# Attention between two feed-forward layers: query and key parts in 32-row float32r tiles, masks split between TensorE and GpSimd

**Trace summary.** One profiled execution on the slowest core, in us unless ns is written; L12 is line 12 of the kernel. 1 busy time (PEld: TensorE's weight loads), 2 busy tenths in 40 slices (PEclk: granted clock), 3 DMA queues, 4 the chain that ended last, 5 costly groups with the idle time before them and its releaser, 6 DMA issues. The chain is left out here.

```text
span 1077.7 us, 18448 instructions
## 1 busy us (share of the span) xinstructions
PE 942.1 (87%) x6627; PEld 679.6 (63%) x6627; DVE 714.8 (66%) x1423; ACT 580.9 (54%) x959; POOL 383.7 (36%) x366
## 2 busy tenths in 40 slices
PE   3999898799953769999989999999699989959998
PEld 2667688699732445555555555554366668959985
DVE  5437686488496887787777887682243685738856
ACT  3444256477313447867666767747344433637742
POOL 2200377677312106161515341000130007767760
PEclk9999999799985789999999999999889989979999
DMA  7150222231320000000000000000113223222118
GB/s 208 40 176 5 87 75 55 68 100 39 109 72 1 1 1 1 2 1 2 3 3 2 2 2 2 2 2 2 50 40 114 71 42 99 55 61 87 59 40 237
DMA packets 79756, 54.40 MB, mean 50 GB/s; under 512 B 13360, under 2 KB 72368, under 8 KB 79408
## 3 DMA queue, kind: packets, MB, share of 16 engines
q1 hardware_dynamic: 73072, 41.25, 13.0%
q0 software_dynamic: 5120, 10.82, 3.4%
q10 hardware_dynamic: 1472, 1.12, 0.4%
HBM read 32.85 MB, written 20.19 MB: 49 GB/s over the span
## 5 line engine op out<-in xcount | busy, mean ns | idle before, releaser
L756 DVE TENSOR_TENSOR h<-ps,silu 128x512 f32<-128x512 f32 (+1 forms) x256 | 150.7, 589 | 202.5 <-ACT silu L486 199.3
L486 ACT ACTIVATE silu<-ps 128x512 f32<-128x512 f32 (+1 forms) x256 | 132.7, 518 | 279.7 <-PE ps L913 279.3
L1371 DVE TENSOR_REDUCE a_negm<-ps 128x1 bf16<-128x384 f32 (+3 forms) x352 | 217.8, 641 | 67.8 <-PE ps L1465 65.1
L1276 ACT ACTIVATE a_pm<-ps 128x1024 f32<-128x1024 f32 x160 | 164.1, 1028 | 78.1 <-PE ps L1486 76.4
L1463 PE MATMUL ps<-a_kt,a_qt 128*128 128x384 bf16 (+3 forms) x512 | 138.1, 312 | 18.0 <-DVE a_negm L1371 16.1
L1484 PE MATMUL ps<-a_qt,a_kt 128*128 128x384 bf16 (+3 forms) x512 | 116.7, 302 | 8.6 <-DMA a_qt<-a_nmt 4.7
L763 DVE TENSOR_TENSOR h_lo<-h,h_hi 128x320 fp32r<-128x320 f32 (+1 forms) x176 | 114.6, 651 | 0.0
L1463 PEld LDWEIGHTS ps<-a_kt,a_qt 128*128 128x128 bf16 x512 | 51.3, 101 | 95.3 <-DVE a_negm L1371 64.8
L913 PE MATMUL ps<-xgthi,whi 128*128 128x320 f32 x256 | 82.0, 320 | 23.9 <-POOL wlo L409 23.9
L1465 PE MATMUL ps<-mask_qk,ident_b 128*128 128x128 bf16 x512 | 100.6, 226 | 0.0
L1500 PE MATMUL ps<-a_pm,a_v 128*32 128x512 f32 (+3 forms) x1024 | 95.5, 444 | 1.1 <-ACT a_yt L1264 1.1
(11 more groups left out here) (236 smaller groups left out, 1949.2 us busy)
## 6 DMA issues: line engine op xcount, KB each, us to landing
routed_rows<-zero SPq DMA_DIRECT2D x16, 512.0 KB, 5.9
first<-routed_rows SPq DMA_DIRECT2D x20, 256.0 KB, 4.9
xn_rows<-xn SPq DMA_DIRECT2D x16, 256.0 KB, 2.4
wraw<-rg SPq DMA_DIRECT2D x16, 256.0 KB, 2.6
wraw<-ru SPq DMA_DIRECT2D x16, 256.0 KB, 3.0
wraw<-rd SPq DMA_DIRECT2D x16, 256.0 KB, 3.7
wraw<-routed_rows SPq DMA_DIRECT2D x12, 256.0 KB, 4.6
x<-x_in SPq DMA_DIRECT2D x4, 512.0 KB, 9.7
```

The lines of the kernel that those rows point to most:

```text
L486: act.activation(s_[:, n % 2, 0:width(n)], ps[:, 2 * (n % 2), 0:width(n)], ACT.Silu).then_inc(S["silu_made"], 1)
L756: dve.tensor_tensor(h_[:, n % SPLITS, 0:w], ps[:, 2 * (n % 2) + 1, 0:w], s_[:, n % 2, 0:w], ALU.mult)\
L1276: act.activation(pm[j % 2][:, c, :], ps[:, bank:bank + 2, :].rearrange("p b c -> p (b c)"), ACT.Exp, scale=SC).then_inc(A["exp_made"], 1)
L1371: dve.tensor_reduce(negm[:, t, h:h + w], src, AX, ALU.max, negate=True).then_inc(A["m_reduced"], 1)
```

**Starting point.**

| | before |
|---|---|
| median of three runs | 1077.91 us (1077.47 to 1078.0) |
| the profiled execution | 1079.55 us, span 1077.7 us |
| mean granted TensorE clock | 0.943 |
| TensorE busy | 942.1 us (87%), 6627 products |
| VectorE busy | 714.8 us (66%) |
| ScalarE busy | 580.9 us (54%) |
| GpSimd busy | 383.7 us (36%) |

**Computes.**

```python
q = qkv[..., :q_size].reshape(bsz, seqlen, 16, 8)          # 16 query heads of 8
k = qkv[..., q_size:q_size + kv_size].reshape(bsz, seqlen, 4, 8)   # 4 key heads, each for 4 query heads
q, k = (rms_norm(q), rms_norm(k))
q = apply_rotary_emb(q, cos, sin) * q_gain[None, None, :, None]
k = apply_rotary_emb(k, cos, sin)
scores = einsum('bqhd,bkhd->bhqk', q, repeat(k, 4, axis=2)) / sqrt(8)
probs = softmax(where(causal, scores, -inf))
y = einsum('bhqk,bkhd->bqhd', probs, vr).reshape(bsz, seqlen, dim)
x = x + ternary_linear(rms_norm(y), w_proj)
```

**Patch.**

- Queries and keys are split into two float32r parts instead of three bf16 parts, stacked into 32 rows (high, high, low against high, low, high, then the row for the maxima). The four key heads lie in the four groups of 32 rows of one tile, and a set of scores takes one query head of each key head. Neighbouring score products take different groups of rows and different banks.
- The mask products of the score pass are gone. GpSimd writes zeros over the masked exponentials of the diagonal blocks (five `affine_select` a set, four sets a batch), and the products with the values wait for that. The maxima keep their mask products, on the full array.
- A set has six slots instead of five: four of 1024 columns and two of 512.
- Maxima, and the DMA that places them, go by half batches (24 reductions a half). The first batch's first maxima start 14 slots ahead of its scores; two maxima a slot follow. Each batch is prepared one batch ahead, in fixed slots; the loop over batches is written out.
- The rotation of all batches but the first, the normalising of x and the last step of the reciprocal root go from VectorE to GpSimd; the root itself is taken as exp(-0.5 ln) on ScalarE instead of a power on GpSimd.

```diff
-                MAX = [(t, h, n, P * (t + 1)) for g in range(GROUPS) for t, n in enumerate((4, 2, 1, 1))
-                       for h in range(REP * g, REP * (g + 1), n)]
+                SETS, HALVES = REP, 2
+                grp = lambda g: slice(RG * g, RG * (g + 1))
+                MAX = [(3, g, i, 1) for i in range(2) for g in range(NKV)] + [(2, g, i, 1) for i in range(2) for g in range(NKV)] +\
+                      [(1, g, 0, 2) for g in range(NKV)] + [(0, g, 0, 2) for g in range(NKV)]
                 NM = len(MAX)
+                NALL = HALVES * BATCH * NM
                 SCORES = [
                     [(0, 0, 0), (1, 0, 512)], [(2, 0, 0), (3, 0, 512)],
-                    [(0, 1, 0), (0, 3, 384), (1, 1, 512), (1, 3, 896)], [(2, 1, 0), (2, 3, 384), (3, 1, 512), (3, 3, 896)],
-                    [(0, 2, 0), (1, 2, 256), (2, 2, 512), (3, 2, 768)],
+                    [(0, 3, 0), (1, 3, 512), (0, 1, 128), (1, 1, 640)], [(2, 3, 0), (3, 3, 512), (2, 1, 128), (3, 1, 640)],
+                    [(0, 2, 0), (1, 2, 512)], [(2, 2, 0), (3, 2, 512)],
                 ]
                 NS = len(SCORES)
-                WHERE = {(r, k): (c, o) for c, lot in enumerate(SCORES) for r, k, o in lot}
-                KEY_ORDER = (0, 1, 3, 2)
+                NSEL = 5
+                KEPT = {(r, k): (c, o) for c, lot in enumerate(SCORES[:4]) for r, k, o in lot}
+                KEPT.update({(r, 2): (4, 256 * r) for r in range(NKV)})
+                KEY_ORDER, KEY_MASKS = (0, 1, 3, 2), (2, 4, 4, 5)
+                LEAD = 14
+                SLOTS = 2 * SETS * BATCH * NS // 2
+                PERIOD = SETS * NS
+                PREPARE = {
+                    0: [("norm_x",)], 2: [("turn_x",)], 3: [("project", 0)], 4: [("project", 1)], 5: [("keep_v",), ("square",)],
+                    6: [("mean_square",)], 7: [("norm",)], 8: [("rotate", 0)], 9: [("rotate", 1)], 10: [("rotate", 2), ("rotate", 3)],
+                    11: [("rotate", 4)], 12: [("high_q", 0), ("high_q", 1), ("stack_k",)], 13: [("low_q",)], 15: [("turn_k",)],
+                    16: [("turn_q", 0)], 17: [("turn_q", 1)], 18: [("turn_q", 2)], 20: [("turn_q", 3)],
+                }
...
                 def order():
...
+                    jobs = [(job[0], 0, *job[1:]) for u in sorted(PREPARE) for job in PREPARE[u] if job not in (("keep_v",), ("turn_q", 2), ("turn_q", 3))]
+                    for at in range(-LEAD, SLOTS + PERIOD):
+                        q, c = divmod(at, NS)
+                        if at == -LEAD + 1:
+                            jobs += [("keep_v", 0), ("turn_q", 0, 2), ("turn_q", 0, 3)]
+                        if (at + 2) % (2 * NS) == 0 and 0 <= (at + 2) // (2 * NS) < HALVES * BATCH:
+                            jobs.append(("place", (at + 2) // (2 * NS)))
+                        if 0 <= at < SLOTS:
+                            jobs.append(("scores", q, c))
+                        for m in (2 * (at + LEAD), 2 * (at + LEAD) + 1):
+                            if m < NALL:
+                                jobs.append(("maximum", m))
+                        if 1 <= q <= SETS * BATCH and c < TPB:
+                            jobs.append(("values", q - 1, c))
+                            if c == TPB - 1:
+                                jobs.append(("keep_o", q - 1))
+                        if 1 <= q <= SETS * BATCH and c == NS - 1:
+                            jobs.append(("turn_y", q - 1))
+                        for name, slot in (("turn_out", PERIOD + 7), ("add_out", PERIOD + 9)):
+                            b, rest = divmod(at - slot, PERIOD)
+                            if rest == 0 and 0 <= b < BATCH:
+                                jobs.append((name, b))
+                        b, u = divmod(at + LEAD, PERIOD)
+                        if b + 1 < BATCH:
+                            jobs += [(job[0], b + 1, *job[1:]) for job in PREPARE.get(u, [])]
                     return jobs
...
+                def rotate(eng, mine, b, n):
...
+                            eng.wait_ge(A["rotated"], 1)
+                        qk = qkv[:, :, 0:HK * HD].rearrange("p t (h d) -> p t h d", d=HD)
+                        mine.link(eng.tensor_tensor(nrm[:], qk, bcast(rs[:], HD), ALU.mult))
+                    elif n == 1:
+                        mine.done(eng.tensor_tensor(rc[:], nrm[:], cos, ALU.mult))
...
+                        eng.tensor_tensor(rot[:], rc[:], rsn[:], ALU.add).then_inc(A["rotated"], 1)
...
-                        def norm(b, p):
-                            if late(b, EARLY):
-                                pool.wait_ge(A["ms_made"], b + 1)
-                                mine.link(pool.tensor_tensor(ms[:, 2, :], ms[:, 1, :], neg_half[:, 0:TPB * HK], ALU.pow))
...
+                        def norm(b):
+                            pool.wait_ge(A["roots_made"], b + 1)
+                            mine.link(refine(mine, pool, ms[:, 2, :], ms[:, 1, :], ms[:, 0, :]))
+                            if b == 1:
+                                pool.wait_ge(A["rotated"], 1)
+                            pool.tensor_tensor(rs[:], ms[:, 2, :].rearrange("p (t h) -> p t h", h=HK),
+                                               bcast_at(gain20[:], 1, TPB), ALU.mult).then_inc(A["rs_made"], 1)
...
+                        def rotate_(b, n):
+                            if b > 0:
+                                rotate(pool, mine, b, n)
+                        def stack_k(b):
+                            pool.wait_ge(A["rotated"], b + 1)
+                            if b > 0:
+                                pool.wait_ge(A["k_turned"], b)
+                            mine.link(pool.tensor_copy(kn[:, :, :, 0:HD], rot[:, :, NH:HK, :]))
+                            pool.tensor_copy(kn[:, :, :, 2 * HD:3 * HD], rot[:, :, NH:HK, :])
+                            pool.tensor_tensor(kn[:, :, :, HD:2 * HD], rot[:, :, NH:HK, :], kn[:, :, :, 0:HD], ALU.subtract)\
+                                .then_inc(A["kn_made"], 1)
+                        def scores(q, c):
+                            if c == NS - 2:
+                                return
+                            pool.wait_ge(A["exp_made"], NS * q + c + 1)
+                            at = pm[q % 2][:, min(c, NS - 2), :]
+                            if c < 2:
+                                diag, pattern = at.rearrange("p (r q) -> p r q", r=2)[:, :, 0:P], [[0, 2], [1, P]]
+                            elif c == NS - 1:
+                                diag, pattern = at.rearrange("p (r q) -> p r q", r=NKV)[:, :, 0:P], [[0, NKV], [1, P]]
+                            else:
+                                diag, pattern = at.rearrange("p (r k q) -> p r k q", r=2, q=P)[:, :, 0:2, :], [[0, 2], [0, 2], [1, P]]
+                            pool.affine_select(out=diag, in_=diag, pattern=pattern, base=0, channel_multiplier=-1,
+                                               compare_op=ALU.is_ge, fill=0.0).then_inc(A["masked"], 1)
...
+                        def high_q(b, n):
+                            act.wait_ge(A["rotated"], b + 1)
+                            if b > 0:
+                                act.wait_ge(A["q_turned"], SETS * b)
+                            act.copy(qn[:, :, :, n * HD:(n + 1) * HD], rot[:, :, 0:NH, :]).then_inc(A["q_high"], 1)
+                        def turn_q(b, i):
+                            act.wait_ge(A["q_turned"], SETS * b + i + 1)
+                            act.copy(qt[b % 3][:, i, :], ps[:, BM, :]).then_inc(A["q_kept"], 1)
...
-                            if not late(b, 1):
-                                dve.memset(qn[:], 0.0).then_inc(A["zeroed"], 1)
-                                for z in kt:
-                                    last = dve.memset(z[:], 0.0)
-                                last.then_inc(A["zeroed"], 1)
...
-                        def split(b, p, n):
-                            mine.wait()
-                            if n == 0:
-                                dve.tensor_copy(r_[0][:], rot[:]).then_inc(A["split"], 1)
-                            elif n == 1:
-                                dve.wait_ge(A["split"], 3 * b + 1)
-                                mine.done(dve.tensor_tensor(rc[:], rot[:], r_[0][:], ALU.subtract))
-                            elif n == 2:
-                                dve.tensor_copy(r_[1][:], rc[:]).then_inc(A["split"], 1)
-                            else:
-                                dve.wait_ge(A["split"], 3 * b + 2)
-                                dve.tensor_tensor(r_[2][:], rc[:], r_[1][:], ALU.subtract).then_inc(A["split"], 1)
...
+                        def low_q(b):
+                            dve.wait_ge(A["q_high"], 2 * b + 1)
+                            dve.tensor_tensor(qn[:, :, :, 2 * HD:3 * HD], rot[:, :, 0:NH, :], qn[:, :, :, 0:HD], ALU.subtract)\
+                               .then_inc(A["q_low"], 1)
+                        def maximum(m):
```

(179 more changed lines are left out.)

313 lines of the change are left out of this document (93 added, 220 removed).

**Estimate beforehand.** VectorE was taken as the new floor of the score stage, 38 to 40 us a batch. About 39 us a batch saves 60 us, the earlier first score 20 us: 80 us less, 998 us, range 950 to 1045.

**After the run.** The edit cost 23.3% of the run time.

The changed kernel takes 1329.95 us (median of 4 runs, 1321.23 to 1335.19) against 1077.69 us (4 runs, 1077.19 to 1078.0): ratio 1.2333, 95% interval 1.2267 to 1.2399, 252 us more. The forecast was 998 us.

A forecast was written before the change was run, and what follows sets the result against it.

The forecast's parts named there:

- the sum: Whole kernel: 60 us less from eight batches of the score stage plus 20 us from an earlier first score, 80 us.
- up to 33 us of reductions a batch: VectorE, score stage: 48 reductions a batch stay, at most 0.69 us each, with some 5 us of other work.
- about 39 us a batch: Score stage: expected batch time after the change, against 46.5 us before; over eight batches 60 us less.
- a milder form of being wrong: Score stage: row tiles that do not overlap or a lower granted clock would eat half of the gain.
- a granted clock like the 0.79 seen just before 400 us: TensorE: a lowered clock, read from the kernel before, that would eat half of the gain; no chance of its own.
- TensorE's 8 us less a batch: Score stage: 64 score masks go (3 us) and paired 32-row tiles cut score columns from about 9 to 4.5 us.
- the floor: Score stage: VectorE's remaining work, 38 to 40 us a batch, taken as the new limit.
- the maxima at their price: TensorE, score stage: the maxima with their masks stay, one tile at a time, with no added cost.
- The forecast's 20 us: Before the first score: waiting for 24 reductions instead of 44 (14 us), less preparation of later batches (some 6 us).
- the forecast's strongest other way: GpSimd: selects cost twice the expected price, values wait; 51 us a batch, about 1094 us; slower overall 0.09.
- the 16 forecast: GpSimd, score stage: 20 selects a batch at 1.25 us for 640 elements, about 16 us.

**Why the prediction was wrong.**

**The main cause, the granted clock, was not in the sum.** The forecast took every TensorE price from the kernel before at the full clock (0.22 us for 512 columns) and said that VectorE, with up to 33 us of reductions a batch, would set the pace at about 39 us a batch. The changed kernel works at a mean clock of 0.57 in the stage, with TensorE busy 98% of it, and takes 80 us a batch. Putting all maxima and scores back on 128 rows of zero-padded keys, with the rest of the change left in, gave a clock of 1.00 and 1111.51 us instead of 1329.95 us: 218 of the 252 us. Nearly all of that is the clock: the same run of jobs, from a projection to the next placing of maxima, takes 24.03 us with 32-row products at 0.50, 14.74 us with them at 1.00, and 14.07 us with 128-row products at 1.00. What lowers it is the products that fill only a part of the array's rows. The kernel before, with its products cut to 32 rows (the rest of their sums left out) and its order and data type kept, fell to 0.53 and 1533 us; with 64 rows to 0.63 and 1464 us. Neither waits of TensorE nor switches between the shapes are its main cause. It was busy 94% before and 90% in the run with 128 rows, both at 1.00. With the masks, and so most of the switches, taken out of the 32-row maxima the clock was still 0.64, at 0.68 changes a us between part-row and 128-row products; with only the maxima on 128 rows it was 0.87, at 0.79 changes a us. That the switches have a small part in it is not excluded.

The Trainium skill, "TensorE: Matmul & The Clock Gate", Part 1, has the clock gated by how busy the engine has been, with the low clock as the state of an idle one. By that page a TensorE busy 98% would run at the full clock; this trace differs, and the measurement decides.

**The forecast named the low clock and priced it too low.** As a milder form of being wrong it named row tiles that do not overlap, or "a granted clock like the 0.79 seen just before 400 us", and let them cost half of the gain. The step that failed is reading the 0.79 of a stretch with little work as the worst case; the stage ran at 0.57. The row tiles did overlap: four score products that take 0.67 us on 128 rows take 0.39 us in 32-row tiles at the full clock.

**TensorE's 8 us less a batch do not exist at the full clock either.** The forecast called no engine saturated alone and let TensorE lose 8 us a batch, so that VectorE became the floor. But TensorE was busy 94% of the stage before, 43 of 46 us a batch. With maxima and scores on 128 rows a batch takes 52 us, from the first exponential at 378 us to the end of the last at 796 us, and TensorE is busy 91% of that, 47 us. Two terms went wrong. First, the masks that left the scores brought nothing on 128 rows. The kernel before makes four score products of 384 and 128 columns with their masks from 508.32 to 508.98 us (the first four lines are two maxima, for the second term):

```profile
507.88 0.33 PE L1463 MATMUL ps<-a_kt,a_qt 128*128 128x384 bf16 x1
508.05 0.22 PE L1465 MATMUL ps<-mask_qk,ident_b 128*128 128x128 bf16 x1
508.10 0.33 PE L1463 MATMUL ps<-a_kt,a_qt 128*128 128x384 bf16 x1
508.26 0.22 PE L1465 MATMUL ps<-mask_qk,ident_b 128*128 128x128 bf16 x1
508.32 0.33 PE L1484 MATMUL ps<-a_qt,a_kt 128*128 128x384 bf16 x1
508.48 0.22 PE L1486 MATMUL ps<-mask_kq,ident_b 128*128 128x128 bf16 x1
508.54 0.22 PE L1484 MATMUL ps<-a_qt,a_kt 128*128 128x128 bf16 x1
...
508.98 0.33 PE L1463 MATMUL ps<-a_kt,a_qt 128*128 128x384 bf16 x1
```

The run with 128 rows makes them without masks from 421.17 to 421.84 us (the first five lines are again for the second term):

```profile
410.50 0.33 PE L1437 MATMUL ps<-a_kt,a_qt 128*128 128x384 f32 x1
410.68 0.23 PE L1441 MATMUL ps<-mask_qk,ident_b 128*128 128x128 bf16 x1
410.72 0.42 PE L1437 MATMUL ps<-a_kt,a_qt 128*128 128x384 f32 x1
410.98 0.23 PE L1441 MATMUL ps<-mask_qk,ident_b 128*128 128x128 bf16 x1
411.14 0.64 PE L1474 MATMUL ps<-a_pm,a_v 128*32 128x256 f32 x8
...
421.17 0.83 PE L1460 MATMUL ps<-a_qt,a_kt 128*128 128x128 f32 x4
421.84 0.33 PE L1437 MATMUL ps<-a_kt,a_qt 128*128 128x128 f32 x2
```

That is 0.66 us and 0.67 us. The weight loads of these float32r products last 192 ns each, those of bf16 98 ns; that this is why was not tried alone. Second, the forecast left the maxima at their price. Two maxima of 384 columns with their masks take 0.44 us in the kernel before (507.88 to 508.32), 0.64 us on 128 rows in float32r (410.50 to 411.14), and 0.95 us in 32-row tiles (512.42 to 513.37 us of the changed kernel), all three at the full clock. For 24 such pairs a batch that makes, as an estimate, 5 us more on 128 rows and 12 us more in 32-row tiles. The 32-row pairs of scores do overlap, but a 32-row maximum and the full-array mask behind it do not: the switches were not in the sum. So the run of jobs that took 14.07 us with 128-row products took 14.74 us with 32-row ones, and the tiles win nothing here even without the low clock. The Trainium skill, "TensorEngine Tiling (Array Packing)", Key Properties, says that a change of tiling mode drains TensorE; the trace agrees, with 0.22 us a pair of switches at the low clock in the kernel before cut to 32 rows.

**What is left of the 33 us between the run with 128 rows and the kernel before** follows from the same rows: 6 us a batch more, 50 us in all, less the 18 us by which the first exponential came earlier. TensorE is busy for about 4 of the 6 us (47 against 43); how the two terms above share in them was not tried. For about 2 it sits idle (5 against 3), and one part of that shows in its waits: the maxima now go by half batches, and scores wait for the DMA that places them twice as often. In the run with 128 rows these waits are, over 360 us (total, times, longest):

```profile
PEld ps L1460 <- DMA a_qt<-a_nmt: 18.1, 14, 1.3
```

That is 2.6 us a batch of its 52; in the kernel before the same waits come to 2.0 us over the same 360 us, 0.3 us a batch.

**What held.** The forecast's 20 us, from a first score that waits for 24 reductions instead of 44 and for less preparation, came as 18 to 19: the first exponential ran at 378 instead of 396 us. The reductions cost what the forecast had (0.694 us for 512 columns against at most 0.69); over all shapes they took 229.9 us, 29 us a batch against up to 33. GpSimd did not become the limit, which was the forecast's strongest other way: 160 selects took 87.2 us, 11 us a batch against the 16 forecast. The kernel was slower for another reason.

**What to carry to other kernels.**

A product on a part of the array's rows is priced by its columns only if the granted clock holds; look for a stretch of the trace where such products dominate, or make a run that changes only their shape, before counting on it. Zero-padding to 128 rows costs no columns, and here it was worth 218 us, though that run was still 3% slower than the kernel before. Count the changes between tiled and full-array products as instructions of their own: next to the maxima they took back what overlapping pairs had saved. And before work is moved to a shape that promises overlap, see which engine has no time left: here it was TensorE, busy 43 of the 46 us of a batch, so at most 3 us could come from anywhere else.

**What the runs showed of the hardware that was not expected.**

- TensorE busy 98% of 600 us at a mean granted clock of 0.57, most of it at the 1.2 GHz level, with products on 32 rows; with 64 of 128 rows in the kernel before still 0.63.
- Products on 32 columns with 128 rows (the values) do not do this: they run beside 128-row products at a clock of 1.00 in the kernel before.
- ScalarE's root by Ln and Exp loads a table for each of the two in every batch, 1.28 us each (16 loads in all; the lines are those from 340 to 960 us, for the seven batches after the first). ScalarE was not the limit.

```profile
L1258 ACT ACT_TABLE_LOAD x7 | 9.0, 1283 | 0.1
L1260 ACT ACT_TABLE_LOAD x7 | 9.0, 1283 | 0.1
```
